# Preact conv kernel: finished sums copied out of PSUM by ScalarE, residual added by GpSimd instead of VectorE

## The diff under test

ScalarE copies each finished sum, scaled, from acc to a region `sums` inside wstage. GpSimd then adds it to the residual rows in osb. A new semaphore `added` tells SyncE when osb may be stored and ScalarE when `sums` may be written again; `drained`, which TensorE waits for, is now counted up by ScalarE. The copies stand at the same steps, e = 2 and e = 11, at the end of ScalarE's step; the adds of the second half stand ahead of GpSimd's row windows of a pair, those of the first half between its pieces. GpSimd's loop is rolled from a different pair.

```diff
--- before.py
+++ after.py
@@ -63,6 +63,8 @@
 ROW_SUMS_AT, TAP_PRODUCTS_AT, CHANNEL_AT = 7, 9, 9
 MEAN_AT, VAR_AT = 12, 16
 ROWS_AT = 3
+
+ADD_AT = (12,)
 XT_SLOTS = 3
 
 
@@ -156,6 +158,8 @@
         uh = sb("uh", [P, 4, BR, H, COLS], F16)
         ul = sb("ul", [P, 4, BR, H, COLS], F16)
         osb = sb("osb", [P, H, 2 * N])
+
+        sums = wstage[:, 0:H * N].rearrange("p (h n) -> p h n", n=N)
 
         acc = ps("acc", [P, 2, N])
         sc = ps("sc", [P, H, N])
@@ -229,11 +233,12 @@
         used = sem("used")
         summed = sem("summed")
         drained = sem("drained")
+        added = sem("added")
         stored = sem("stored")
 
 
 
-        U0, HI0, LO0, USED0, DR0, ST0 = 2, 2, 2, 4, 4, 16
+        U0, HI0, LO0, USED0, DR0, ST0, AD0 = 2, 2, 2, 4, 4, 16, 4
 
         block = ctx.enter_context(nc.Block())
 
@@ -247,6 +252,7 @@
         @block.sync
         def _(sp):
             sp.sem_inc(stored, ST0)
+            sp.sem_inc(added, AD0)
             sp.dma_start(wraw, w_d1.rearrange("p h k m -> p (h k m)")).then_inc(w_loaded[0], 16)
             sp.dma_start(wf_c1, w_c1.rearrange("p h m -> p (h m)")).then_inc(w_loaded[1], 16)
 
@@ -273,7 +279,7 @@
                     load_image(i + 1)
                 for q in range(PAIRS):
 
-                    sp.wait_ge(drained, 4 * (PAIRS * i + q) + 4 + DR0)
+                    sp.wait_ge(added, 4 * (PAIRS * i + q) + 4 + AD0)
                     sp.dma_start(out_v[i, q], osb[:]).then_inc(stored, 16)
                     if not (last and q == PAIRS - 1):
 
@@ -325,13 +331,24 @@
                 pool.wait_ge(geps_done, image + 1)
                 nc.gpsimd.tensor_tensor(grs[:], gvar[:], ghalf[:], ALU.pow).then_inc(gpow_done, 1)
 
-            def split_rows(p, q, g):
+            def add(p, b):
+
+                pool.wait_ge(res_loaded, 16 * p + 16)
+                for m in range(H):
+                    pool.wait_ge(drained, 2 * (2 * p + b) + m + 1 + DR0)
+                    rows = osb[:, m].rearrange("p (j b c) -> p b j c", b=2, c=COLS)[:, b]
+                    nc.gpsimd.tensor_tensor(rows, rows, sums[:, m, :].rearrange("p (r c) -> p r c", c=COLS),
+                                            ALU.add).then_inc(added, 1)
+
+            def split_rows(p, q, g, adds=None):
 
 
                 pool.wait_ge(xn_done, p + 1)
                 steps = [0]
 
                 def at_gate():
+                    if adds is not None and steps[0] == ADD_AT[0] - ROWS_AT:
+                        add(*adds)
                     if g is not None:
                         pool.wait_ge(lo_done, g + steps[0] - 1 + LO0)
                     steps[0] += 1
@@ -368,16 +385,23 @@
 
             def ahead(i, q):
 
-                split_rows(PAIRS * i + q + 2, (q + 2) % PAIRS, IMG * i + STEPS * q + ROWS_AT)
-
+                p = PAIRS * i + q
+                if not (isinstance(p, int) and p == 0):
+                    add(p - 1, 1)
+                split_rows(p + 2, (q + 2) % PAIRS, IMG * i + STEPS * q + ROWS_AT, (p, 0))
+
+            ahead(0, 0)
             with pool.Fori(0, B - 1) as i:
-                ahead(i, 0)
                 ahead(i, 1)
                 root(i + 1)
                 ahead(i, 2)
                 ahead(i, 3)
-            ahead(B - 1, 0)
+                ahead(i + 1, 0)
             ahead(B - 1, 1)
+            for p in range(PAIRS * B - 2, PAIRS * B):
+                add(p - 1, 1)
+                add(p, 0)
+            add(PAIRS * B - 1, 1)
 
 
         @block.scalar
@@ -433,6 +457,17 @@
                     ins = nc.scalar.activation(yc[other, 1, :], yp[rows, 1, :], ACT.Relu, bias=vec[rows, 1:2],
                                                scale=wdescale[rows, 1:2])
                 ins.then_inc(y_done, 1)
+
+            def drain(p, b, last=False):
+
+                for m in range(H):
+                    if last and m == 0:
+                        act.wait_ge(summed, 1)
+                    else:
+                        act.wait_ge(used, TAPS * (2 * p + b + 1) + USED0)
+                    act.wait_ge(added, 2 * (2 * p + b - 1) + m + 1 + AD0)
+                    nc.scalar.activation(sums[:, m, :], acc[:, m, :], ACT.Copy,
+                                         scale=wdescale[:, 2:3]).then_inc(drained, 1)
 
             def tap_bias(p):
                 act.wait_ge(d_done, p + 1)
@@ -479,6 +514,10 @@
                         tap_bias(p + 1)
                     if e == HIDDEN_C_AT:
                         hidden_c(p + 1)
+                if e == DRAIN_AT and not (isinstance(p, int) and p == 0):
+                    drain(p - 1, 1)
+                if e == TAPS + DRAIN_AT:
+                    drain(p, 0)
 
             for l in range(ROLL):
                 step(0, l, False)
@@ -490,6 +529,7 @@
             for l in range(ROLL, IMG):
                 step(B - 1, l, True)
             high(B * IMG - 1, IMG - 1)
+            drain(PAIRS * B - 1, 1, last=True)
 
 
         @block.vector
@@ -656,20 +696,6 @@
                 dve.wait_ge(hi_done, g + 1 + HI0)
                 nc.vector.tensor_tensor(flat(ul[:, l % 4]), u[:, l % 2], flat(uh[:, l % 4]),
                                         ALU.subtract).then_inc(lo_done, 1)
-
-            def drain(p, b, last=False):
-
-                dve.wait_ge(res_loaded, 16 * p + 16)
-                for m in range(H):
-                    if last and m == 0:
-                        dve.wait_ge(summed, 1)
-                    else:
-                        dve.wait_ge(used, TAPS * (2 * p + b + 1) + USED0)
-                    rows = osb[:, m].rearrange("p (j b c) -> p b j c", b=2, c=COLS)[:, b]
-                    nc.vector.scalar_tensor_tensor(
-                        out=rows, in0=acc[:, m, :].rearrange("p (r c) -> p r c", c=COLS),
-                        scalar=wdescale[:, 2:3], in1=rows, op0=ALU.mult, op1=ALU.add).then_inc(drained, 1)
-
 
             weight_max(0)
             weight_max(1)
@@ -731,10 +757,6 @@
                         group_eps(i + 1)
                     if q == 2 and e == ROOT_AT:
                         group_root(i + 1)
-                if e == DRAIN_AT and not (isinstance(p, int) and p == 0):
-                    drain(p - 1, 1)
-                if e == TAPS + DRAIN_AT:
-                    drain(p, 0)
                 if q == 0 and e == NORMALISE_AT:
                     normalise(i, p + 2, 2)
                 if q >= 2 and e == NORMALISE_AT and not last:
@@ -761,7 +783,6 @@
             for l in range(ROLL, IMG):
                 step(B - 1, l, True)
             low(B * IMG - 1, IMG - 1)
-            drain(PAIRS * B - 1, 1, last=True)
 
 
         @block.tensor
```

## What the kernel has to compute

```python
# x: (8, 256, 64, 64) float32;  W: (256, 256, 9);  cm = 64;  K = 3
x0 = x
x = _gn(x)                                     # group norm, 32 groups
yc = relu(einsum('bnhw,mn->bmhw', x, w_c1) + b_c1)
c  = einsum('bmhw,nm->bnhw', yc, w_c2) + b_c2
yd = relu(_conv3x3(x, w_d1, b_d1))
d  = einsum('bmhw,km->bkhw', yd, w_d2) + b_d2
patches = _extract_patches(x)                  # 9 shifted copies (taps)
attn = 1.0 + tanh(d[:, None] + c[:, :, None])
out = einsum('bnkhw,onk->bohw', patches * attn, W)
return x0 + out
```

## Where the time went without the edit

| | |
|---|---|
| median of three runs | 2195.31 us (2193.13 to 2198.4) |
| profiled execution, its time | 2198.33 us |
| its span | 2196.2 us |
| mean granted TensorE clock | 0.988 of full |
| TensorE matmul busy | 2084.1 us (95%) |
| VectorE busy | 1788.1 us (81%) |
| ScalarE busy | 1594.5 us (73%) |
| GpSimd busy | 698.6 us (32%) |
| chain that ended last, TensorE's share | 92% |

### One profiled run, no edit

How to read it: one execution, slowest core, us unless ns; L and a number is a source line. 1 busy time by engine, 2 the same in 40 slices (tenths; PEclk the granted TensorE clock), 3 DMA queues, 4 the chain that set the end, 5 groups by cost and what they waited for, 6 DMA issues and landing times.

```text
span 2196.2 us, 48424 instructions
## 1 busy us (share of the span) xinstructions
PE 2084.1 (95%) x18032; PEld 875.6 (40%) x18032; DVE 1788.1 (81%) x1822; ACT 1594.5 (73%) x2117; POOL 698.6 (32%) x513
## 2 busy tenths in 40 slices
PE   1599999999989999999999999999998999999998
PEld 1244443444434444344443444444443444444443
DVE  6689877898878987798886988789887898787776
ACT  1577776777767777677776777777777777777765
POOL 1533333333323333233333333233333333333200
PEclk9799999999999999999999999999999999999999
DMA  3020111300112100311102111121111201111101
GB/s 147 20 102 15 40 39 41 116 22 19 40 70 87 40 20 21 117 40 40 40 21 98 40 40 40 40 78 40 40 40 41 98 20 40 40 40 40 39 11 49
DMA packets 27810, 107.93 MB, mean 49 GB/s; under 512 B 1824, under 2 KB 2464, under 8 KB 27296
## 3 DMA queue, kind: packets, MB, share of 16 engines
q1 hardware_dynamic: 27264, 104.47, 12.8%
q10 hardware_dynamic: 288, 0.07, 0.0%
HBM read 70.98 MB, written 33.55 MB: 48 GB/s over the span
## 4 chain that ended last, share of the span: by engine, by line
PE 92%; issue 4%; DVE 2%; ACT 2%; POOL 1%; ACTq 0%; DVEq 0%; POOLq 0%
PE acc L833 66%; PE yp L852 12%; PE sc L788 6%; PE sc L784 3%; PE yp L871 2%; PE yp L880 2%; PE yp L862 1%; ACT t L400 1%; PE acc L807 0%; DVE bnst L563 0%; ACT uh L407 0%; POOL xt L294 0%; POOL xn L316 0%; DVE u L649 0%; DVE wpart L516 0%
## 5 line engine op out<-in xcount | busy, mean ns | idle before, releaser
L400 ACT ACTIVATE t<-sc,vec 128x512 f32<-128x512 f32 x1152 | 713.2, 658 | 502.0 <-PE sc L788 400.0
L649 DVE SCALAR_TENSOR_TENSOR u<-t,xn 128x1024 f32<-128x1024 f32 x576 | 703.6, 1221 | 322.8 <-ACT t L400 321.3
L833 PE MATMUL acc<-uh,wh 64*128 64x512 f16 x4576 | 872.1, 377 | 2.4 <-DVE osb L669 2.4
L833 PE MATMUL acc<-ul,wh 64*128 64x512 f16 x4576 | 865.1, 374 | 0.0
L833 PE MATMUL acc<-uh,wl 64*128 64x512 f16 x4576 | 864.9, 374 | 0.0
L657 DVE TENSOR_TENSOR ul<-u,uh 128x1024 f16<-128x1024 f32 x576 | 708.5, 1230 | 0.0
L407 ACT ACTIVATE uh<-u 128x1024 f16<-128x1024 f32 x576 | 608.9, 1057 | 0.4 <-DVE u L649 0.4
L294 POOL TENSOR_TENSOR xt<-xn 128x528 f32<-128x528 f32 x248 | 327.4, 1321 | 791.2 <-DVE ul L657 587.5
L299 POOL TENSOR_TENSOR xtl<-xt,xth 128x528 f16<-128x528 f32 x248 | 356.0, 1436 | 501.5 <-DVE ul L657 496.1
L833 PEld LDWEIGHTS acc<-uh,wh 64*128 64x128 f16 x4576 | 222.5, 94 | 425.3 <-PE acc L833 156.9
L833 PEld LDWEIGHTS acc<-uh,wl 64*128 64x128 f16 x4576 | 223.4, 94 | 266.9 <-issue 1.3
(11 more groups left out here) (79 smaller groups left out, 822.7 us busy)
## 6 DMA issues: line engine op xcount, KB each, us to landing
xraw<-in_x_dram SPq DMA_DIRECT2D x32, 1024.0 KB, 9.2
osb<-in_x_dram SPq DMA_DIRECT2D x32, 1024.0 KB, 5.2
out_dram<-osb SPq DMA_DIRECT2D x32, 1024.0 KB, 4.0
wstage<-in_w_out_dram SPq DMA_DIRECT2D x1, 1280.0 KB, 14.6
osb<-in_w_out_dram SPq DMA_DIRECT2D x1, 1024.0 KB, 16.0
uh<-in_w_d_dram SPq DMA_DIRECT2D x1, 576.0 KB, 3.9
dsel<-in_delta_dram SPq DMA_DIRECT2D x1, 576.0 KB, 11.9
gavg<-in_group_avg_dram ACTq DMA_DIRECT2D x1, 64.0 KB, 3.8
```

Source lines behind the costliest of these rows:

```text
L400: nc.scalar.activation(t[:, :, h, :], sc[:, h, :].rearrange("p (r c) -> p r c", c=COLS), ACT.Tanh, bias=vec[:, 2 + h:3 + h]).then_inc(t_do ...
L649: nc.vector.scalar_tensor_tensor(out=u[:, l % 2].rearrange("p (r c) -> p r c", c=COLS), in0=t[:].rearrange("p r h c -> p (r h) c"), scalar ...
L833: ins = nc.tensor.matmul(acc[:, m, :].rearrange("p (r c) -> p r c", c=COLS)[:, rows], w[part, h, ORDER[k], m * P:(m + 1) * P], v[part, l % ...
```

## A guess before measuring

TensorE was taken to bound the kernel. 2195 us + 34 (late tanh of step 13) + 2 (the end) - 3 (once-per-image waits) = 2228 us, range 2204 to 2246 us; slower 0.84.

## Timing with the edit

The edit cost 1.6% of the run time.

| | before | after |
|---|---|---|
| median (4 runs each) | 2196.86 us | 2231.64 us |
| ratio, 95% interval | | 1.0158 [1.0136, 1.018] |
| span of the profiled execution | 2196.2 us | 2229.5 us |
| mean granted TensorE clock | 0.988 | 0.987 |

What follows compares the result with a forecast made beforehand.

Steps and rivals of the forecast that it cites:

- TensorE is the limit and VectorE's relief is worth little: Middle windows: TensorE always busy, VectorE at 81% not the limit; 90.3 us of drains taken off it worth little by themselves.
- The copies at e = 2, the drain of the half before, hide in ScalarE's idle time: Drain at e = 2: copies take about 1.2 us, and tanh of the fourth step had 2.97 us idle before it.
- The copies at e = 11 delay the tanh of step 13 and cost about 1.1 us in each of 31 pairs, 34 us: Drain at e = 11: tanh of step 13 starts at 1061.3 instead of 1059.81; TensorE stands about 1.1 us per pair, 34 us.
- ScalarE's extra work itself is not the cause: Drain at e = 11: ScalarE stands until the half's last product, then copies (1.15 us), with tanh of step 12 after them.
- The end costs 2 us more: Kernel's end: a copy and a GpSimd add (1.3 us a piece) replace one VectorE drain, adding about 2 us.
- The waits once per image give back some 3 us because VectorE is freer: Once-per-image waits (4.7 us for a tanh in one): may give back some 3 us as VectorE is freer.
- The rival, that TensorE has more slack at step 14 than one pair shows: TensorE's queue at step 14: more slack, plus shorter once-per-image tanh waits, ends near 2188 us; faster by over 0.2% given 0.09.

## Review

### Why the prediction was right

The main cause of the loss is ScalarE's order of work at the end of a pair's first half. ScalarE has to stand until TensorE's last product of the half and then makes the two copies. Only then come the tanh of step 12, the high part, the small convolution's outputs for the next pair (dsb and three pieces of yc) and the tanh of step 13, for which TensorE's scores of step 14 wait. This chain takes 6.21 us to the start of that last tanh, where TensorE leaves room for about 5.1, so it issues those scores 1.10 us late. The price is 1.10 us in each of 31 pairs, 34.05 us in all; the span grew by 33.3. With the three yc pieces spread over three steps, and every copy and every GpSimd add kept, the kernel took 2200.03 us, ratio 1.0004 [0.9994, 1.0014] to the kernel before.

Point by point:

- *TensorE is the limit and VectorE's relief is worth little.* It held. VectorE lost 90.3 us of drains but its busy time fell only from 1788.1 to 1752.6 us, as other instructions took longer, its low parts 33.3 us (741.8 us against 708.5). The median of no step of TensorE became shorter by more than 0.02 us.
- *The copies at e = 2, the drain of the half before, hide in ScalarE's idle time.* It held: with only the drain of a pair's first half, at e = 11, given back to VectorE the kernel took 2199.22 us, ratio 1.0007 [0.9997, 1.0017].
- *The copies at e = 11 delay the tanh of step 13 and cost about 1.1 us in each of 31 pairs, 34 us.* It held in size as well: 1.10 us and 34.05 us. The start of that tanh was forecast 6.33 us after the end of the half (1061.3 less 1054.97), and it came 6.21 us after the first copy began. The sum rested on distances between starts on ScalarE, and that is what made it right, because the durations were off: one copy lasted 0.68 us in the mean, where 0.60 us was taken from a copy without a scale, but both together push the next instruction back by 1.16 us, and 1.15 was counted.
- *ScalarE's extra work itself is not the cause.* The prediction said this only by putting the copies behind the wait. With two more copies of the same shape made 3 us earlier on ScalarE in the kernel before, TensorE's step stayed at 2.83 us and the kernel took 2190.69 us.
- *The end costs 2 us more.* From the last scores to the end the trace shows 1.7 us more.
- *The waits once per image give back some 3 us because VectorE is freer.* This term is not shown. In the two profiled executions 2.3 us were given back in the first steps of an image, but 24 runs of the kernel before alone lie between 2193.69 and 2202.95 us, so a gain of that size can be chance, and that it came near 3 us is luck. The reason is doubtful too. The kernel before with the two early copies added gained 13.0 us in these steps with VectorE's drains just as before.
- *The rival, that TensorE has more slack at step 14 than one pair shows,* is refuted: the distance between the scores of steps 13 and 14 is 3.92 to 3.94 us in each of the 31 pairs. The rival that GpSimd's adds cost time, which the prediction did not name, is refuted as well: with the adds on VectorE and none on GpSimd, the kernel took 2247.39 us and lost the same 34.04 us at that step.

### What to carry to other kernels

When work is moved to an engine with idle time, look for where it must stand, not how much of the time the engine is busy. ScalarE works its program in order, so where it waits for the end of a stage, all that stands behind the wait is pushed back. Take the chain from the release of the wait to the next result that the limiting engine needs, add it up by distances between starts in one period of the trace, and compare it with the room there. Count in it what used to be done ahead of the release: here not the 1.16 us of copies alone but also the tanh of step 12 moved behind the end of the half. That tanh started 2.50 us later, idle time of ScalarE took up 1.04 us and the room ahead of the scores 0.36, and TensorE lost the remaining 1.10. Moving 1.6 us of other work out of that chain, which cost nothing measurable, restored the time.

### What the runs showed of the hardware beyond that

GpSimd and VectorE hold each other up when both read two operands from SBUF. VectorE's low part (u less uh, both in SBUF) has a mean of 1288 ns in the kernel after against 1230 before. The cause is not that it runs beside GpSimd's add. The add comes first and pushes GpSimd's next row window to a later time, when VectorE is at a low part. GpSimd first, then VectorE, in the timeline of the kernel after:

```profile
1069.49 2.50 POOL L340 TENSOR_TENSOR osb<-osb,wstage 128x512 f32<-128x512 f32 x2 [3.88 <-ACT wstage L469]
1071.94 1.31 POOL L300 TENSOR_TENSOR xt<-xn 128x528 f32<-128x528 f32 x1
...
1071.15 1.23 DVE L689 SCALAR_TENSOR_TENSOR u<-t,xn 128x1024 f32<-128x1024 f32 x1 [4.11 <-ACT t L424]
1072.29 2.05 DVE L697 TENSOR_TENSOR ul<-u,uh 128x1024 f16<-128x1024 f32 x1
```

The add has ended at 1071.99. The low part starts at 1072.29 beside a window that ends at 1073.25, and takes 2.05 us instead of 1.22: of the 0.96 us in which both were under way it lost 0.83. By the trace 57 of the 576 low parts overlap a window alone in the kernel after, with a mean of 1.93 us, and 27 in the kernel before, with 1.51 us. Low parts with nothing of GpSimd's beside them take 1.22 us. With the drain of the first half back on VectorE, and so without GpSimd's add there, the 57 are 27 again (mean 1.79 us). Which one starts first matters. Here the low part started first, and it is GpSimd that was held up, 3.56 us for two windows where one alone takes 1.30:

```profile
1167.25 1.31 DVE L697 TENSOR_TENSOR ul<-u,uh 128x1024 f16<-128x1024 f32 x1
1167.44 3.56 POOL L300 TENSOR_TENSOR xt<-xn 128x528 f32<-128x528 f32 x2
```

The gate u = (1 + t) * x, with t in PSUM and only xn in SBUF, kept its time beside GpSimd's add (1.23 us at 1071.15, a mean of 1221 ns before and 1222 after). The Trainium skill, "GPSIMD Engine Reference", section "Specifications", says that GpSimd's SBUF interfaces are shared with VectorE and that instructions of VectorE with two SBUF inputs contend for them. The trace agrees, with 2.05 us for the low part against 1.22. Here it cost nothing, since VectorE was not the limit: with the low parts still at 1287 ns and only the yc pieces spread, the kernel took 2200.03 us.

The first steps of an image differ from kernel to kernel without any change to the work there. At the tanh of step 5 of an image, the first in the body of its loop, ScalarE pauses for nothing that the profile shows ("issue" in the view of waits). The length of the pause varies even within one execution. In the kernel before the two tanh of that step have 3.0 to 6.0 us of it in each of six turns of the loop, and TensorE's step e = 2 of the same image takes 4.4 to 7.4 us. These are the totals for one execution of each kernel, beside what the steps e = 0 to 4 took against the kernel before:

| kernel | ScalarE's tanh behind issue | steps e = 0 to 4 |
|---|---|---|
| before | 25.5 us | |
| after | 20.0 | -2.3 us |
| yc pieces spread | 28.2 | +3.9 |
| first half's drain back on VectorE | 21.8 | -1.0 |
| early copies added to the kernel before | 16.6 (4.5 of it at the kernel's first tanh) | -13.0 |
| adds on VectorE instead of GpSimd | 34.6 | +14.7 |

Both columns rank the kernels alike. The three small differences lie within the 9.3 us by which runs of the kernel before scatter; the other two are borne out by all runs, with ratios to the kernel before of 0.9967 [0.9956, 0.9977] for the early copies and 1.0228 [1.021, 1.0246] for the adds on VectorE, where the kernel after has 1.0158 [1.0136, 1.018]. What makes ScalarE pause there, and what these two kernels change about it, stays open; no run isolated it.
